# Reordering the first group's work on all engines of a cross-attention and FFN kernel

### Which function is being tuned?

```python
def _L0_xattn_ref(query, key_value, key_mask, Wq, bq, Wk, bk, Wv, bv, Wo, bo):
    Q = query @ Wq + bq
    K = key_value @ Wk + bk
    V = key_value @ Wv + bv
    scores = jnp.einsum('bqh,bkh->bqk', Q, K) / jnp.sqrt(jnp.float32(hid))
    scores = jnp.where(key_mask[:, None, :], scores, jnp.float32(-1000000000.0))
    attn = jax.nn.softmax(scores, axis=-1)
    context = jnp.einsum('bqk,bkh->bqh', attn, V)
    return context @ Wo + bo

def _L0_ffn_ref(x, theta, phi, theta_noise, phi_noise):
    real = jnp.einsum('bti,io->bto', x, jnp.cos(theta + theta_noise))
    imag = jnp.einsum('bti,io->bto', x, jnp.sin(phi + phi_noise))
    return jnp.sqrt(real * real + imag * imag)
x = x + _L0_xattn_ref(_layernorm(x, axis=-1), ctx_1024, mask_BxS2_bk0, ...)
x = x + _L0_ffn_ref(_layernorm(x, axis=-1), L0_ffn_theta, ...)
return x
```

### Which lines change?

The first group's queues are put in another order on SyncE, GpSimd, TensorE, ScalarE and VectorE. The load of phi's first half is issued before the wait that holds the second group's transposed x. The third group's scores (`scores(2, 0)`), a block before, become single score matmuls between the matmuls of four half products of the imaginary part (`imag_and_score`). The output bias of the second batch's `vw` is added by a matmul of one row of ones with `bo_rows` instead of by VectorE, and the result is copied out of PSUM by ScalarE. The functions that do the work on a tile are otherwise the same.

```diff
@@ SyncE
             load_angles(0, 1)
+            load_angles(1, 0)
             sp.wait_ge(scores_mm, 1)
             load_xT(1, 0)
-            load_angles(1, 0)
             load_angles(1, 1)
...
-            transpose_h(0, [0])
+            transpose_h(0, [0, 1])
             sp.wait_ge(scores_mm, 2)
             load_xT(0, 1)
-            transpose_h(0, [1])
+            transpose_h(0, [2])
             sp.wait_ge(x2_made, TILES)
             load_x(0, 1)
-            transpose_h(0, [2])
@@ GpSimd
             rstd_first(0)
+            rstd_first(1)
             add_noise(1)
-            rstd_first(1)
             rstd_of_x(1)
...
             rstd_of_x2(1, 0)
+            rstd_of_x2(1, 1)
             rstd_of_x(2)
-            rstd_of_x2(1, 1)
@@ TensorE
+            def imag_and_score(j, half, first):
+                bank_ = prep[j]
+                if half == 0:
+                    pe.wait_ge(re_squared, j + 1)
+                for k in range(CH // 2 * half, CH // 2 * half + CH // 2):
+                    nc.tensor.matmul(bank_[:, :], hT[j][:, 0, k, :], w_hi[1][:, k, :], start=(k == 0), stop=False)
+                    score(2, 0, first + 2 * (k % 2))
+                    nc.tensor.matmul(bank_[:, :], hT[j][:, 0, k, :], w_lo[1][:, k, :], start=False, stop=False)
+                    score(2, 0, first + 2 * (k % 2) + 1)
+                    last = nc.tensor.matmul(bank_[:, :], hT[j][:, 1, k, :], w_hi[1][:, k, :],
+                                            start=False, stop=(k == CH - 1))
+                if half == 1:
+                    last.then_inc(im_mm, 1)
...
+                    if b == 1:
+                        last = nc.tensor.matmul(bank_[0:KEYS, :], ones_keys[0:1, 0:KEYS], bo_rows[0:1, :],
+                                                start=False, stop=True)
                     last.then_inc(vw_mm, 1)
...
             values_of(1, 1)
+            project_values(1, 0)
+            attend_first(2)
+            pe.wait_ge(ld_bo, 16)
+            project_values(1, 1)
             scores(1, 1)
-            project_values(1, 0)
-            project_values(1, 1)
-            attend_first(2)
             attend_first(3)
...
-            scores(2, 0)
             feed_first(1, 0, 0)
             feed_first(1, 0, 1)
+            feed_first(0, 1, 0)
             feed_first(2, 0, 0)
-            feed_first(0, 1, 0)
+            feed_first(0, 1, 1)
             feed_first(2, 0, 1)
-            feed_first(1, 1, 0)
-            feed_first(2, 1, 0)
+            imag_and_score(1, 0, 0)
+            imag_and_score(1, 1, CH)
             pe.wait_ge(vw_stacked, 3 * 16)
             attend(1, 1, 0)
-            feed_first(0, 1, 1)
+            imag_and_score(2, 0, 2 * CH)
             attend(1, 1, 1)
             feed_first(3, 0, 0)
-            feed_first(1, 1, 1)
             attend(1, 1, 2)
             feed_first(3, 0, 1)
-            feed_first(2, 1, 1)
+            imag_and_score(2, 1, 3 * CH)
             feed_first(3, 1, 0)
@@ ScalarE
+            high_first(0)
             values_turned(1, 1)
-            high_first(0)
             sine(0, 1)
-            high_half_of_sine(0, 1)
+            turns_of(1, 0)
+            act.wait_ge(vw_mm, 2)
+            nc.scalar.activation(vw[:, 1, :], pT_bank[0:KEYS, :], ACT.Copy).then_inc(vw_ready, 1)
             high_first(1)
-            turns_of(1, 0)
             act.wait_ge(vw_ready, 2)
...
+            high_half_of_sine(0, 1)
+            turns_of(1, 1)
             sine(1, 0)
+            high_first(2)
             high_half_of_sine(1, 0)
+            sine(1, 1)
             square_first(0, 0)
-            high_first(2)
-            turns_of(1, 1)
+            high_half_of_sine(1, 1)
             act.wait_ge(vw_scale_made, 1)
...
-            sine(1, 1)
             exps(1)
             high_probs(1)
@@ VectorE
             residual(0, 0, 0)
+            reduce_angle(0, 0)
             stats_and_mean(0, 0, 0)
-            reduce_angle(0, 0)
             residual(0, 0, 1)
+            stats_and_mean(0, 0, 1)
+            normal_first(0)
             reduce_angle(0, 1)
-            normal_first(0)
-            stats_and_mean(0, 0, 1)
             low_half(0, 0)
+            residual(0, 0, 2)
+            normal_first(1)
+            stats_and_mean(0, 0, 2)
             low_half_of_sine(0, 0)
-            normal_first(1)
-            low_half_of_sine(0, 1)
-            values_ready(1)
-            residual(0, 0, 2)
-            reduce_angle(1, 0)
-            stats_and_mean(0, 0, 2)
-            logits_of(1, 1)
             low_half(0, 1)
             normal_first(2)
+            reduce_angle(1, 0)
+            low_half_of_sine(0, 1)
+            reduce_angle(1, 1)
+            low_half(0, 2)
...
```

More of the change, by code:

```diff
@@ L508, in project_values @@
                 last = nc.tensor.matmul(bank_[0:KEYS, :], vT[:, k, KEYS * b:KEYS * b + KEYS], wo[:, k, :],
-                                        start=(n == 0), stop=(n == CH - 1))
+                                        start=(n == 0), stop=(n == CH - 1 and b == 0))
                 if n == CH - 1:
+                    if b == 1:
+                        last = nc.tensor.matmul(bank_[0:KEYS, :], ones_keys[0:1, 0:KEYS], bo_rows[0:1, :],
+                                                start=False, stop=True)
                     last.then_inc(vw_mm, 1)
@@ L791, in _ @@
             values_turned(0, 1)
+            exps(0)
             values_turned(0, 2)
-            exps(0)
             values_turned(0, 3)
@@ L797, in _ @@
             values_turned(1, 2)
+            values_turned(1, 3)
             act.wait_ge(quarter_made, 1)
             turns_of(0, 0)
-            values_turned(1, 3)
             turns_of(0, 1)
@@ L825, in _ @@
             square_first(1, 0)
+            square_first(0, 1)
             high_first(3)
-            high_half_of_sine(1, 1)
             square_first(2, 0)
             high_half(1, 1, 0)
-            square_first(0, 1)
+            square_first(1, 1)
             square_first(3, 0)
+            square_first(2, 1)
             high_half(1, 1, 1)
-            square_first(1, 1)
             high_half(1, 1, 2)
-            square_first(2, 1)
             square_first(3, 1)
@@ L1058, in _, with values_ready @@
             nc.vector.tensor_tensor(c_keys[:, :], c_mid[:, :], keep_off[:, :], ALU.add).then_inc(c_ready, 1)
-            def values_ready(b):
-                dve.wait_ge(vw_mm, b + 1)
-                nc.vector.tensor_tensor(vw[:, b, :], (prep[0], pT_bank)[b][0:KEYS, :], bo_rows[:, :], ALU.add).then_inc(vw_ready, 1)
+            def values_ready():
+                dve.wait_ge(vw_mm, 1)
+                nc.vector.tensor_tensor(vw[:, 0, :], prep[0][0:KEYS, :], bo_rows[:, :], ALU.add).then_inc(vw_ready, 1)
             softmax_shift(0, 0)
@@ L1069, in _ @@
             dve.wait_ge(ld_bo, 16)
-            values_ready(0)
+            values_ready()
             dve.wait_ge(stats1_made, 2)
@@ L1094, in _ @@
             residual(0, 0, 3)
-            low_half(0, 2)
-            reduce_angle(1, 1)
+            low_half_of_sine(1, 0)
+            logits_of(1, 1)
             top_of(1)
-            low_half_of_sine(1, 0)
-            stats_and_mean(0, 0, 3)
+            low_half_of_sine(1, 1)
             dve.wait_ge(vw_hi_ready, 1)
@@ L1103, in _ @@
                                            op1=ALU.subtract).then_inc(vw_lo_ready, 1)
+            stats_and_mean(0, 0, 3)
+            low_probs(1)
             normal_first(3)
-            low_probs(1)
+            stats_of_x(0, 1, [0])
             low_half(0, 3)
@@ L1108, in _ @@
             softmax_total(1)
-            low_half_of_sine(1, 1)
-            stats_of_x(0, 1)
+            stats_of_x(0, 1, [1, 2])
             residual(1, 1, 0)
             stats_and_mean(1, 1, 0)
+            stats_of_x(0, 1, [3])
             residual(1, 1, 1)
+            stats_and_mean(1, 1, 1)
+            low_half(1, 0)
             dve.wait_ge(stats1_made, 3)
             mean_of_x(2)
-            stats_and_mean(1, 1, 1)
-            low_half(1, 0)
+            add_squares_first(0)
             residual(1, 1, 2)
+            add_squares_first(1)
             stats_and_mean(1, 1, 2)
             logits_of(2, 0)
+            low_half(1, 1)
             top_of(2)
-            low_half(1, 1)
             residual(1, 1, 3)
-            add_squares_first(0)
-            add_squares_first(1)
             low_half(1, 2)
+            add_squares_first(2)
             stats_and_mean(1, 1, 3)
@@ L1129, in _ @@
             softmax_total(2)
-            add_squares_first(2)
             def step(n, b, blk):
```

### What does the profiler show before the change?

One profiled execution on the slowest core, in us unless ns is written; L12 is line 12 of the kernel. 1 busy time (PEld: TensorE's weight loads), 2 busy tenths in 40 slices (PEclk: granted clock), 3 DMA queues, 4 the chain that ended last, 5 costly groups with the idle time before them and its releaser, 6 DMA issues.

```text
span 248.6 us, 3982 instructions
## 1 busy us (share of the span) xinstructions
PE 237.8 (96%) x1281; PEld 138.2 (56%) x1281; DVE 170.0 (68%) x340; ACT 147.0 (59%) x255; POOL 51.9 (21%) x154
## 2 busy tenths in 40 slices
PE   7999996979999999999999999999999999999992
PEld 2898683544444485447644764476446744444471
DVE  1774989687697877587758775877587753873443
ACT  2312597693379537954786468746883589266433
POOL 1002055320511233013210331043104410132000
PEclk9999999799999999999999999999999999999999
DMA  6999959496039725873496448743674325413622
GB/s 185 403 430 410 417 151 200 170 236 110 3 84 253 274 111 127 211 235 148 98 236 216 169 96 224 228 170 84 218 228 190 73 54 87 169 42 84 208 77 98
DMA packets 48525, 44.80 MB, mean 180 GB/s; under 512 B 42518, under 2 KB 42774, under 8 KB 45309
## 3 DMA queue, kind: packets, MB, share of 16 engines
q1 hardware_dynamic: 47557, 43.37, 56.9%
q0 software_dynamic: 288, 1.05, 2.4%
q10 hardware_dynamic: 664, 0.18, 0.3%
HBM read 25.66 MB, written 8.39 MB: 137 GB/s over the span
## 4 chain that ended last, share of the span: by engine, by line
PE 62%; DMA 17%; DVE 7%; ACT 6%; issue 3%; POOL 2%; SPq 1%; ACTq 0%; POOLq 0%; DVEq 0%
PE re L487 7%; PE re L489 6%; PE re L488 6%; PE im L487 6%; PE im L489 6%; PE im L488 6%; PE score_bank L519 6%; DMA angle_w<-in_phi 5%; DMA hT<-h_split 5%; DMA xTb<-in_xT 3%; DMA wqT<-in_WqT 3%; DMA out_rows<-wv 2%; PE att L465 2%; PE att L463 2%; PE re L536 2%
## 5 line engine op out<-in xcount | busy, mean ns | idle before, releaser
L487 PE MATMUL re<-w_hi,hT 128*128 128x512 f16 x104 | 40.2, 386 | 1.9 <-DMA hT<-h_split 1.9
L487 PE MATMUL im<-w_hi,hT 128*128 128x512 f16 x104 | 39.4, 379 | 1.8 <-DMA hT<-h_split 1.8
L744 ACT ACTIVATE h<-x,shift,rstd 128x512 f32<-128x512 f32 x28 | 22.6, 809 | 29.5 <-POOL shift L370 29.5
L488 PE MATMUL re<-w_lo,hT 128*128 128x512 f16 x104 | 40.0, 384 | 0.0
L489 PE MATMUL re<-w_hi,hT 128*128 128x512 f16 x104 | 39.9, 384 | 0.0
L489 PE MATMUL im<-w_hi,hT 128*128 128x512 f16 x104 | 39.4, 379 | 0.0
L488 PE MATMUL im<-w_lo,hT 128*128 128x512 f16 x104 | 39.4, 379 | 0.0
L1023 DVE SCALAR_TENSOR_TENSOR h_split<-h,h_split 128x512 f16<-128x512 f32 x32 | 22.1, 690 | 20.1 <-ACT h_split L748 19.4
L519 PEld LDWEIGHTS score_bank<-a_keys,xTb 128*128 128x128 f32 x160 | 29.8, 190 | 7.6 <-DMA xTb<-in_xT 0.9
L519 PE MATMUL score_bank<-a_keys,xTb 128*128 128x77 f32 x160 | 27.4, 253 | 0.4 <-DMA xTb<-in_xT 0.4
L992 DVE SCALAR_TENSOR_TENSOR x<-att,inv_total,xb 128x512 f32<-128x512 f32 x32 | 23.6, 737 | 6.0 <-PE att L465 6.0
(11 more groups left out here) (164 smaller groups left out, 421.9 us busy)
## 6 DMA issues: line engine op xcount, KB each, us to landing
xTb<-in_xT SPq DMA_DIRECT2D x8, 1024.0 KB, 5.8
xb<-in_x SPq DMA_DIRECT2D x8, 1024.0 KB, 5.7
out_rows<-wv SPq DMA_DIRECT2D x7, 1024.0 KB, 4.8
wk<-in_Wk SPq DMA_DIRECT2D x2, 512.0 KB, 5.5
wqT<-in_WqT SPq DMA_DIRECT2D x4, 256.0 KB, 7.4
wv<-in_Wv SPq DMA_DIRECT2D x1, 1024.0 KB, 13.1
wo<-in_Wo SPq DMA_DIRECT2D x1, 1024.0 KB, 15.6
angle_w<-in_theta SPq DMA_DIRECT2D x2, 512.0 KB, 18.7
```

Source lines behind the costliest of these rows:

```text
L487: nc.tensor.matmul(bank_[:, :], hT[j][:, 0, k, :], w_hi[part][:, k, :], start=(k == 0), stop=False)
L488: nc.tensor.matmul(bank_[:, :], hT[j][:, 0, k, :], w_lo[part][:, k, :], start=False, stop=False)
L744: nc.scalar.activation(h[j % 2][:, :], x2[b][:, j, :], ACT.Identity, bias=shift2[:, j:j + 1], scale=rstd2[:, j:j + 1]).then_inc(h_made, 1)
```

### What were the times without the change?

| | |
|---|---|
| time, median of 3 runs | 250.26 us (249.92 to 252.36) |
| profiled execution: time, span | 250.36 us, 248.6 us |
| TensorE matmul busy | 237.8 us (96%) |
| VectorE, ScalarE, GpSimd busy | 170.0 us (68%), 147.0 us (59%), 51.9 us (21%) |
| mean granted TensorE clock | 0.992 of full speed |
| chain that ended last | TensorE 62%, DMA 17%, VectorE 7%, ScalarE 6% |

### What was expected?

TensorE was taken to bound the changed stage: 1.9 + 1.8 + 1.7 - 0.9 = 4.5 us at best, less 1 to 2 us for a new wait, leaving 3 us. Forecast 247.3 us, 8 in 10 between 245.3 and 250.2.

### Did it help?

New time over old: 0.9859, so faster.

The changed kernel takes 246.26 us (median of 20 executions, 245.61 to 250.9), the kernel before 250.09 us beside it (20 executions). The ratio is 0.9859, 95% interval 0.9835 to 0.9883: 1.4% or about 3.5 us faster. Disturbed executions are left out of all ratios, of the changed kernel six of 20 (249.96 to 250.9 us, at a mean granted clock of 0.977 to 0.979); the profiled execution of one experiment, the one with the scores as a block, was such a one, so its waits are read here and not its length.

What follows compares the result with a forecast made beforehand.

Steps and rivals of the forecast that it cites:

- What there was to win: 1.9 + 1.8 us of waits and 1.7 us of half speed: TensorE in the changed stage: waits for the first and third tiles' h, plus half-speed matmuls, 5.4 us to be had.
- The first wait goes because phi's earlier load frees GpSimd and brings the first h 0.5 to 1 us sooner: First tile: GpSimd no longer stands for phi before normalising; VectorE's added angle reduction limits the gain to 0.5 to 1 us.
- The bias matmul costs 0.9 us: TensorE, in the gap before the first product: the bias row as one more f32 matmul, about 0.9 us taken off the gain.
- The third tile's wait goes because the score block no longer stands there: TensorE at the third tile: the 1.77 us wait mostly goes, since 3.8 us of scores run later between imaginary products.
- The scores cost the same when mixed: TensorE, third group's scores between imaginary products: priced the same as the block's 3.8 us.
- A new wait of 1 to 2 us at the second group's attention: Attention comes near 58 us, but its probabilities' transposition moves up only perhaps 1.5 us, so 1 to 2 us are lost.

### Why was the prediction right, and which of its terms were not?

The forecast was 247.3 us, and the measured time is 246.26 us, 1.4% faster than before. The main cause is that TensorE no longer stops for long in the first group's products. Before, it waited 1.92 us for the first tile's transposed h (the normalised rows), and behind that wait its matmuls ran at 0.61 to 0.63 us instead of 0.38 us (granted clock 0.83 over 10 us); later it waited 1.77 us for the third tile's h. The changed stage, from the first transposition of probabilities on TensorE to the third group's first attention matmul, went from 57.40 us to 53.52 us. Putting nine matmuls on zeros into the first gap of the kernel before and splitting and transposing the third tile earlier, with nothing else of the change, brought 3.34 us of these 3.88 us, and a ratio of 0.989 (0.9824 to 0.9957) against the change's 0.9859.

*What there was to win: 1.9 + 1.8 us of waits and 1.7 us of half speed.* Right as a list, and the gain did come from it. The half-speed term was taken from one profiled execution, where the slow products cost 1.5 us; the fill of that gap alone shortened the stage by 1.86 us in its profile but gave a ratio of only 0.9973 (0.9937 to 1.001), and by the mean clocks not every execution of the kernel before has the slow stretch. The Trainium skill ("TensorE: Matmul & The Clock Gate", Part 1, "What's actually happening") names two states of the array's clock, 1.2 and 2.4 GHz, the lower one after idling. The trace agrees: 0.43 us from matmul to matmul in the slow stretch, 0.216 us outside it.

*The first wait goes because phi's earlier load frees GpSimd and brings the first h 0.5 to 1 us sooner.* This step failed. GpSimd, which stands until phi's first half has landed, was free 2.5 us sooner (30.89 for 33.40 us), and h itself was made 1.15 us sooner, but its high half had to wait for ScalarE, which was still rounding theta's weights, and started only 0.40 us sooner (36.03 for 36.43 us). The transposition was issued 0.42 us sooner (37.47 for 37.89 us) and took 6.5 us to land instead of 5.7 us, so TensorE could start on it at 44.01 us, later than before (43.55 us). The wait shrank to 0.31 us because TensorE came 2.07 us later, 1.0 us of it by the bias matmul and 0.55 us by waiting for ScalarE earlier. With phi's load put back in the changed kernel the stage was 0.79 us longer and the clock stayed at 1.00: the load is worth about a fifth of the stage's gain. The longer landing goes with a longer issue on SyncE's queue, 2.46 us instead of 1.60 us; why is not shown. The DMA engines were not more loaded by their busy share, which over 37.5 to 44 us was 1.00 after and 1.10 before.

*The bias matmul costs 0.9 us.* Wrong in sign. It lasts 1.0 us, but in a stretch where TensorE would have waited. With it left out, TensorE waited 2.01 us, the granted clock fell to 0.83, and the kernel was 2.2 us slower by the ratios to the kernel before (0.9947 against 0.9859), 2.18 us by the stage: 1.7 us of slow products, and 0.49 us because the first h landed later, whose cause is open. In three of ten executions without the matmul the clock held, and they took 246.3 to 246.9 us.

*The third tile's wait goes because the score block no longer stands there.* The wait went, but not for that reason. With the block where it was, and the third tile's high half taken ahead of a square on ScalarE, its low half ahead of another wait on VectorE and its transposition ahead of a load, the wait vanished too, and the kernel before became 1.3 us faster (ratio 0.9948, 0.9916 to 0.9981). Without the block TensorE comes to the third tile sooner, at 50.63 us where it began to wait at 54.17 us before, so it needs that h sooner. In the changed kernel the high half runs at 44.51 us instead of 48.36 us and the transposition is issued at 46.10 us instead of 49.80 us. That this earlier order is what removes the wait in the changed kernel too is read from these times; it was not undone there by itself.

*The scores cost the same when mixed.* They cost less: a mixed score adds 0.18 us, 2.84 us for 16, and the block took 3.62 us. These 0.8 us were left out of the sum; less the 0.34 us by which the first product starts later in the stage, they are near the 0.54 us that the filled gap and the earlier third tile do not explain. But mixing is also what the rest of the new order needs. With the scores as a block in it, TensorE waited 2.98 us until VectorE had read the score bank, ran at half speed behind that in the profiled execution, and the kernel was 1.7 to 3.4% slower than before.

*A new wait of 1 to 2 us at the second group's attention.* It did not come. TensorE reached it at 58.53 us, as foreseen, but the probabilities' transposition was issued at 54.34 us, 2.1 us sooner than before and not 1.5, and no wait is recorded.

That the sum came near is in part luck, since errors cancelled. In the two profiled executions the stage's 3.88 us are these, with the forecast's term in brackets: the first product, 0.34 us later (1.0 us sooner, 1.9 less 0.9 for the bias); the third tile's wait, 1.93 us from matmul to matmul (1.8); the slow products, 1.5 us (1.7); the cheaper scores, 0.8 us (nothing); the wait at the attention, none (1 to 2 us lost). So about 1.3 us too much at the first product stood against 0.8 us and 1 to 2 us that were missing or wrongly taken off.

### What carries over to other kernels?

A wait of the engine that bounds the kernel may be paid twice, so look at the durations of the instructions behind it and at the granted clock before pricing it, in more than one execution; work put into such a gap can cost less than nothing, as the bias matmul did. When several queues are reordered together, the part that the reasoning starts from (here phi's earlier load) need not be the part that pays: moving one tile's split ahead of other work, and a filler in a gap, were enough for most of the gain. And a block that is harmless in the old order (the scores) can become the worst wait in the new one, so parts of a reordering can't be judged one by one from the old trace.

### What was not expected of the hardware?

At the first product, waits of 1.92, 1.83 and 2.01 us were followed by matmuls of 0.61 to 0.63 us and a granted clock of 0.83 over 10 us, in the profiled executions of three different kernels; with waits there of 1.02 and 0.31 us, or none behind the nine filling matmuls, the clock read 1.00. The 1.77 us wait at the third tile, in the kernel before, was not followed by a lower clock. The length of a wait alone does not settle it: in one execution, of the kernel with the scores as a block, the clock fell to 0.52 over 40 to 50 us and the only wait of TensorE from 30 to 50 us was one of 0.55 us, and without the bias matmul the mean clock stayed at 0.999 to 1.0 in three of ten executions. Nine matmuls on zeros, whose result is overwritten, kept the clock up in the two profiled executions that had them. The Trainium skill ("Perfetto Trace Analysis", "Matmul Optimizations") asks for matmuls back to back, since the engine scales its power with its use; the kernel without the bias matmul shows it at its plainest, with 1.0 us less work and 2.2 us more time.
